# A graph network, an attention layer and six experts on one core: expert tiles of 128 rows in place of 256

## What was changed

A tile has 128 rows. The number of tiles that covers the worst case becomes 45, 41 and 29, 115 in all, and each tile's transposes, the moving side of layers 1 and 2, the row blocks of layer 3, the evictions and the transfers are halved. The weights staged per tile are of the same size as before. The rings keep their depth in tiles, and `after_tile` still places two blocks after each tile from a part's third tile on.

```diff
-T = 256
+T = 128
+JT = T // 128
 PARTS = (10, 9, 6)
 TILES = tuple((2 * GROUP * n + EXPERTS * (T - 1)) // T for n in PARTS)
...
-                load(f"third_in{k % 3}", g_x[k % 3], sorted_d[p][T * z:T * (z + 1)].rearrange("(j p) d -> p j d", p=128))
+                load(f"third_in{k % 3}", g_x[k % 3][:, 0:JT], sorted_d[p][T * z:T * (z + 1)].rearrange("(j p) d -> p j d", p=128))
...
-                    for j in range(2):
+                    for j in range(JT):
                         last = pe.transpose(ph(k % 2)[:, c, j * 128:(j + 1) * 128], g_x[k % 3][:, j, c * 128:(c + 1) * 128],
...
-                        last = mm(ph(2 + k % 2)[:, o, :], g_w1[k % 2][:, c, o * 128:(o + 1) * 128],
-                                  g_xT[k % 2][:, c, :], c == 0, c == 1)
+                        last = mm(ph(2 + k % 2)[:, o, 0:T], g_w1[k % 2][:, c, o * 128:(o + 1) * 128],
+                                  g_xT[k % 2][:, c, 0:T], c == 0, c == 1)
...
-                for j in range(2):
+                for j in range(JT):
                     for c in range(2):
                         last = mm(ph(6 + k % 2)[:, j, :], g_h2[k % 2][:, c, j * 128:(j + 1) * 128],
                                   wexpv[:, 2, e, c, :].rearrange("p e n -> p (e n)"), c == 0, c == 1)
...
-                v.tensor_tensor(g_y[k % 2], ph(6 + k % 2), b3_bc[:, picked_expert(k), :].to_broadcast([128, 2, D]),
+                v.tensor_tensor(g_y[k % 2][:, 0:JT], ph(6 + k % 2)[:, 0:JT], b3_bc[:, picked_expert(k), :].to_broadcast([128, JT, D]),
                                 ALU.add).then_inc(s("g_y"), 1)
```

More of the change, by code:

```diff
@@ L505, in tile_out @@
                      y_d[TPART[k]][T * (k - TILE0[TPART[k]]):T * (k - TILE0[TPART[k]] + 1)]
-                     .rearrange("(j p) d -> p j d", p=128), g_y[k % 2])
+                     .rearrange("(j p) d -> p j d", p=128), g_y[k % 2][:, 0:JT])
             def block_out(b):
@@ L1020, in layer2 @@
                     for c in range(2):
-                        last = mm(ph(4 + k % 2)[:, o, :], g_w2[k % 2][:, c, o * 128:(o + 1) * 128],
-                                  g_h1[k % 2][:, c, :], c == 0, c == 1)
+                        last = mm(ph(4 + k % 2)[:, o, 0:T], g_w2[k % 2][:, c, o * 128:(o + 1) * 128],
+                                  g_h1[k % 2][:, c, 0:T], c == 0, c == 1)
                 last.then_inc(s("g_h2"), 1)
@@ L1219, in turned @@
                 freed(act, s("g_h1"), k - 1)
-                act.activation(g_xT[k % 2], ph(k % 2), ACT.Copy).then_inc(s("g_xT"), 1)
+                act.activation(g_xT[k % 2][:, :, 0:T], ph(k % 2)[:, :, 0:T], ACT.Copy).then_inc(s("g_xT"), 1)
             def relu1(k):
@@ L1226, in relu1 @@
                 for o in range(2):
-                    ins = act.activation(g_h1[k % 2][:, o], ph(2 + k % 2)[:, o], ACT.Relu,
+                    ins = act.activation(g_h1[k % 2][:, o, 0:T], ph(2 + k % 2)[:, o, 0:T], ACT.Relu,
                                          bias=eb_c[:, 0, e, o:o + 1].rearrange("p a b -> p (a b)"))
@@ L1235, in relu2 @@
                 for o in range(2):
-                    ins = act.activation(g_h2[k % 2][:, o], ph(4 + k % 2)[:, o], ACT.Relu,
+                    ins = act.activation(g_h2[k % 2][:, o, 0:T], ph(4 + k % 2)[:, o, 0:T], ACT.Relu,
                                          bias=eb_c[:, 1, e, o:o + 1].rearrange("p a b -> p (a b)"))
```

## The program it belongs to

```python
rh = relu(features @ router_w1 + router_b1)
expert_logits = softmax(rh @ router_w2 + router_b2)
top_w, top_i = top_k(expert_logits, 2)
routing_weights = softmax(top_w)
h1 = relu(einsum('bsd,edh->bseh', features, expert_w1) + expert_b1)      # e = 6 experts, 256 x 256
h2 = relu(einsum('bseh,ehf->bsef', h1, expert_w2) + expert_b2)
expert_out = einsum('bsef,efo->bseo', h2, expert_w3) + expert_b3
sel = take_along_axis(expert_out, top_i[..., None], axis=2)
out = x + sum(sel * routing_weights[..., None], axis=2)
```

## The kernel as it stood

| | before |
|---|---|
| median time, 3 runs | 2698.5 us |
| time of the profiled execution | 2698.68 us |
| its span in the trace | 2696.8 us |
| PE busy, share of the span | 2022.9 us, 75% |
| DVE | 1528.5 us, 57% |
| ACT | 608.4 us, 23% |
| POOL | 1669.6 us, 62% |
| DMA moved | 378.46 MB |

### Its profile

How to read it: one execution, slowest core, us unless ns; L and a number is a source line. 1 busy time by engine, 2 the same in 40 slices (tenths; PEclk the granted TensorE clock), 3 DMA queues, 4 the chain that set the end, 5 groups by cost and what they waited for, 6 DMA issues and landing times.

```text
span 2696.8 us, 38648 instructions
## 1 busy us (share of the span) xinstructions
PE 2022.9 (75%) x11133; PEld 1580.9 (59%) x11133; DVE 1528.5 (57%) x3710; ACT 608.4 (23%) x2634; POOL 1669.6 (62%) x1277
## 2 busy tenths in 40 slices
PE   4787867765877877787777887777746656999992
PEld 1233346754666666666666665666535555888882
DVE  2645349987666566666665665666634544226253
ACT  0222238861111111111101111111102112343330
POOL 4333336678888888888888888888843246407064
PEclk8788776567888898888888988888877677999996
DMA  3333368854445444544554445444453243536363
GB/s 107 142 140 144 143 216 296 296 178 106 125 128 145 121 124 127 145 120 124 131 141 121 122 120 145 128 123 121 115 168 107 90 129 108 148 96 196 102 183 92
DMA packets 302638, 378.46 MB, mean 140 GB/s; under 512 B 111923, under 2 KB 255886, under 8 KB 299431
## 3 DMA queue, kind: packets, MB, share of 16 engines
q1 hardware_dynamic: 160988, 233.86, 26.1%
q0 software_dynamic: 141568, 143.66, 21.8%
HBM read 291.44 MB, written 84.76 MB: 139 GB/s over the span
## 4 chain that ended last, share of the span: by engine, by line
PE 27%; DMA 17%; DVE 12%; SPq 6%; issue 6%; POOL 5%; DVEq 2%; ACT 1%; ACTq 0%; POOLq 0%
PE bank L679 26%; DMA self_rows<-l_self 9%; SPq L332 6%; DMA work<-xn_rows 5%; POOL wexp L620 3%; DVE onehot L1636 2%; DMA wexp<-xn_rows,a_src 1%; DVE work L1486 1%; POOL g_all L666 1%; DVE work L1484 1%; PE bank L1001 1%; DVE acc L1648 1%; DVEq L1476 1%; DVE st L1272 1%; DVE work L1712 1%
## 5 line engine op out<-in xcount | busy, mean ns | idle before, releaser
L620 POOL DMA_INDIRECT wexp<-xn_rows,a_src x900 | 1128.0, 1253 | 274.0 <-issue 257.8
L679 PE MATMUL bank<-wexp,onehot 125*125 125x257 f32 x1800 | 520.7, 443 | 206.1 <-DVE acc L1648 163.9
L679 PEld LDWEIGHTS bank<-wexp,onehot 125*125 125x125 f32 x1800 | 386.1, 223 | 323.4 <-issue 218.2
L1648 DVE TENSOR_TENSOR acc<-bank,acc 125x257 f32 x450 | 190.6, 424 | 421.2 <-PE bank L679 342.2
L679 PE MATMUL bank<-work,w_s 128*128 128x250 f32 x800 | 220.5, 425 | 96.0 <-ACT work L1133 95.3
L1636 DVE TENSOR_SCALAR onehot<-iota_r,a_rel,a_hi 125x125 f32<-125x125 f32 x900 | 292.1, 397 | 0.0
L666 POOL DMA_INDIRECT g_all<-y_d,work x100 | 125.9, 1259 | 232.9 <-DMA y_d<-g_all 127.1
L679 PE MATMUL bank<-g_all 128*128 128x256 f32 x1040 | 239.8, 384 | 11.5 <-issue 5.7
L679 PEld LDWEIGHTS bank<-work,w_s 128*128 128x128 f32 x800 | 170.1, 216 | 130.0 <-ACT work L1133 103.4
L571 POOL TENSOR_TENSOR wexp<-wexp,awe 125x2048 f32<-125x2048 f32 x25 | 112.9, 4514 | 186.8 <-DMA wexp<-in_attr 186.8
L679 PEld LDWEIGHTS bank<-g_all 128*128 128x128 f32 x1040 | 195.1, 193 | 37.9 <-issue 11.8
(11 more groups left out here) (262 smaller groups left out, 2868.8 us busy)
## 6 DMA issues: line engine op xcount, KB each, us to landing
wexp<-lr_d SPq DMA_DIRECT2D x75, 750.0 KB
wexp<-in_attr SPq DMA_DIRECT2D x25, 1000.0 KB
g_all<-sorted_d SPq DMA_DIRECT2D x65, 256.0 KB
y_d<-g_all SPq DMA_DIRECT2D x65, 256.0 KB, 2.6
wexp<-xn_rows,a_src POOLq DMA_INDIRECT x900, 4.2
work<-xn_rows SPq DMA_DIRECT2D x50, 250.0 KB
sorted_d<-spare SPq DMA_DIRECT2D x48, 256.0 KB, 7.5
sorted_d<-spare SPq DMA_DIRECT2D x24, 384.0 KB, 7.4
```

Of the source, the lines that this page charges most:

```text
L620: pool.indirect_dma_start(ring[:, 2 * z + k, 0:D], None, xn_rows, bass.IndirectOffsetOnAxis(ap=a_src[:, n // CS, j:j + 1], axis=0)).then_i ...
L679: return pe.matmul(o, l, r, start=first, stop=last_, **kw)
L1648: v.tensor_tensor(to, bank[3 + z % 2][0:R, 0:D + 1], to, ALU.add).then_inc(s("summed"), 1)
```

## Measured

New time over old: 1.0064, so slower.

The changed kernel takes 2715.47 us (median of four runs, 2714.39 to 2716.49) beside 2698.89 us before (four runs, 2694.99 to 2700.13): a ratio of 1.0064, 95% interval 1.0046 to 1.0081. The profiled executions have spans of 2712.6 and 2696.8 us, 15.8 us apart.

The account below looks back on a forecast made before the run. TensorE was taken to bound the expert tiles, and gathers the boundaries between parts. Tiles -42 us and boundaries +57 us gave +15 us, less a few us already held: 2712 us, 8 times in 10 between 2698 and 2738 us.

Parts of the forecast that it names:

- Short tiles save 42 us on TensorE: Expert tiles: 65 tiles of 5.62 us (365 us) become 115 of 2.81 us (323 us), 42 us less.
- The boundaries add 57 us, less a few that the time before already held: Between parts: 69 and 63 us to the last sum, of which tiles use 39 and 36.5, losing 30 and 27 us.
- It is the gathers that pace the boundary: Combining the previous part: two gathers per block, 3.02 us; VectorE waits for them ahead of its weight copy, stopping TensorE.
- The doubled weight copies fit: VectorE's weight copies, 0.44 us each, double in number but were expected to fit.
- The way to the other side: the look-ahead hides more of the gathers, 15 us for each boundary: TensorE's and the ring of four's look-ahead cuts boundaries to 15 us each, about 2686 us; faster by over 0.2%: chance 0.10.
- The sum, +15 us: Whole kernel: -42 us on tiles and +57 us at boundaries, less a few us of waits already there before.

## Afterwards

### Why the prediction was right, and which of its terms were off

The main cause of the slowdown: two blocks of the previous part are still summed after each tile, while a tile now holds half the rows. The four gathers of two blocks keep GpSimd for about 6.3 us (40 gathers took 63.0 us), VectorE waits for them in its program order ahead of the next tile's weight copies, and TensorE, which needs 2.87 us for a tile, waits for these copies. At the two boundaries between parts this lost 66.0 us where the kernel before lost 11.6. It was shown from both sides: with one block after each short tile the loss was 23 us and the kernel took 2680.4 us, 0.7% less than before; with four blocks after each tile of 256 rows, and no short tile, the loss was 60.6 us and the kernel took 2747.1 us.

Point by point:

- *Short tiles save 42 us on TensorE.* Right in kind, too large: 35 us. The prediction took half of 5.62 us for a tile, 2.81 us. The trace has 2.87 us, for 16 short records take 1.79 us, 0.112 us each and not 0.108, and so 115 tiles cost 7 us more. In such stretches weight loads are busy for 18.9 of 20 us, where long matmuls left them at 17.6. The Trainium skill's page "TensorE: Matmul & The Clock Gate", section "LDWEIGHTS (loading the stationary operand)", puts a load of 128 columns at 128/1.2, an estimate of 107 ns; the trace agrees as far as records with one load each follow one another every 112 ns, while a single load's record lasts 192 ns on average (2330 to 2400 us) and so overlaps the next.
- *The boundaries add 57 us, less a few that the time before already held.* Right in mechanism, and close in size: 54 us net. The last sums were expected 69 and 63 us behind a part's last tile and came after 71.4 and 64.7 us; 40 gathers took 63.0 us in place of 60.4. TensorE could use the time of 12.7 tiles and not of 14 at the first, and of 11.7 and not 13 at the second. So 30 and 27 us became 34.9 and 31.1. That the net comes out close is in part luck: the loss was 9 us larger than expected, and the time before already held 11.6 us of it and not a few. Those 11.6 us were also not the gathers' alone, as the prediction took them to be (6.04 us of gathers behind 5.62 us): from 2440 to 2475 us of the kernel before, 43% of the chain of waits is output stores, and over all tiles GpSimd waited 11.1 us for VectorE's sums, where the changed kernel has 0.6 us of such waits.
- *It is the gathers that pace the boundary.* Right. Without the output stores of those blocks the kernel took 2714.4 us, the time of the changed kernel; without half of the gathers 2696.6 us. What the prediction did not see is how close the next limit lies: with half the gathers the stores with their two buffers took over at about 5.3 us for two blocks, and only with half the gathers and these stores away together did the time fall to 2670.9 us.
- *The doubled weight copies fit.* Right outside the boundaries, where VectorE waits for TensorE and tiles come every 2.87 us. At the boundaries they are part of the 3.8 us that VectorE needs for a tile with two blocks.
- *The way to the other side: the look-ahead hides more of the gathers, 15 us for each boundary.* It did not: the two boundaries lost 34.9 and 31.1 us. Beginning the sums two tiles later gave 8.5 us at the boundaries together, and the last sums came no earlier.
- *The sum, +15 us.* The expert tiles alone became 22 us longer (379.2 to 401.2 us), so the sum was 7 us short there; the mis-sized tile is 7 us of it and the end of the pipeline, which the sum left out, 3.5 us (as it runs empty it saves 3.0 us with short tiles and 6.5 us with long ones), against 3 us less at the boundaries. That the forecast of 2712 us came within 3.5 us of the measured 2715.5 is partly luck, for the profiled execution also reached the first expert tile 5.6 us earlier, 2264.2 against 2269.8 us. That part was not foreseen and is not settled. VectorE's last routing work ahead of the tiles already began 5.0 us earlier, and five other kernels with tiles of 128 rows, alike up to that place, reached the first tile at 2266.6 to 2269.0 us, so single executions scatter by nearly as much.

On reading the gathers: their records on GpSimd last 1.27 us on average, but the rows land a median of 4.5 us after issue. The Trainium skill's page "Perfetto Trace Analysis", section "DMA Instruction — SWDGE (GPSIMD)", says that such a record ends when the descriptors are generated and not when the data have moved; the two numbers agree with it. The first, with 0.30 us between two gathers, is the pace of many; the second is the delay of the last.

### What to carry to other kernels

When a loop's step is made smaller, look for all work that is tied to the step by count: side work that was just hidden behind the old step (about 6 us behind 5.62) is not hidden behind half of it. Re-pair it by the time that it takes, not by the number of steps; here that one line is the difference between 0.6% slower and 0.7% faster. And when a limit is taken away in an experiment and much of the loss stays (44 of 66 us here), look for the next limit in the same place before giving up the first: here three stood behind one another, at about 6.3, 5.3 and 3.8 us for two blocks.

### What the runs showed of the hardware

- A 128-column float32 record with a fresh 128x128 weight load costs 0.112 us at the full clock (16 in 1.79 us, granted clock 1.00), a 256-column record 0.216 us (24 in 5.18 us). Halving the moving side nearly halves the time, and the loads still run beside the matmuls: from 2380 to 2400 us of the changed kernel they are busy for 18.9 us while matmuls fill all 20.
- At the boundaries of the changed kernel the granted clock fell. This is its window from 2580 to 2600 us:

```profile
2580.00:2600.00 20.00, 14.38 (x65) 12.61 (x66) 12.92 (x31) 4.53 (x14) 16.04 (x14) 0.67 0.58 161
```

  There a mean of 0.67 was granted, between the levels of 1.2 and 2.4 GHz (0.50 and 1.00), after TensorE had been held up between its tiles (busy for 12.3 of the 20 us before, at 0.99), and the 20 records of a tile took up to 5.46 us in place of 2.65. With the stores away the boundaries lost as much, paced by the gathers; how much the clock alone costs there was not separated. Little room is left for it: at the first boundary the ten slow tiles took 63.4 us and the 40 gathers 63.0 us, with hardly a wait of GpSimd, and at the second the nine slow tiles took 56.7 us and the 36 gathers 56.2 us.
